# A gated graph scan: zeros in the column data instead of a mask, coefficients scaled once, copies moved from GpSimd and VectorE to ScalarE

### Which function is being tuned?

```python
dinv = where(d != 0, 1 / d, 0)          # d = sum(adj, -1)
norm_adjT = swapaxes(adj, 1, 2) * dinv[:, :, None]
def step(h, i):
    x = h_e[:, i]
    x_par = einsum('bj,bjd->bd', norm_adjT[:, i], h)
    r, z = split(x @ W_ioux.T + b_ioux + x_par @ W_iouh.T + b_iouh, 2, axis=1)
    r, z = sigmoid(r), sigmoid(z)
    hc = tanh(x @ W_coux.T + b_coux + x_par * r @ W_couh.T + b_couh)
    h_new = z * x_par + (1.0 - z) * hc
    h = update(h, i, h_new)             # later nodes see the new row
    return h, None
out = layernorm(x + scan(step, x, arange(512)))
```

### Which lines change?

The host puts zeros into `adj_cols` where the mask had them, so the mask, VectorE's multiplication by it and its semaphore go, and TensorE waits for the transfer. The coefficients are multiplied by `dinv` once, on 64 partitions, stored to `pairs_dv` and loaded from there. The features and the first coefficients of a block are loaded before the gap between blocks. `by_node`, the copy of a finished group (`keep`) and the normalisation of the ends move to ScalarE; GpSimd prepares it for two ends at a time, in twice as many slots, and stores two ends with one transfer. VectorE's wait for GpSimd's update stands one product later.

```diff
     # sync
+            sp.dma_start(pairs[0][0:NU, :], adj_pairs).then_inc(raw_ld, 16)
+            sp.dma_start(dv[0][0:NU], dinv).then_inc(raw_ld, 16)
+            sp.wait_ge(pairs_scaled, SUB - 1)
+            sp.dma_start(pairs_dv, pairs[0][0:NU, :]).then_inc(pairs_st, 16)
+            sp.wait_ge(pairs_st, 16)
...
+            for blk in range(2 * SUPER):
+                sp.wait_ge(own_done, blk * NS + 1)
+                sp.dma_start(feats[:], x3T[blk]).then_inc(feats_ld, 16)
+                sub_loads(blk * NS)
+                sp.wait_ge(h_done, blk * BLK + 1)
+                for g in range(NO):
+                    if g >= 2:
+                        sp.wait_ge(blk_full, blk * NO + g - 1)
+                    if g == 2:
+                        sp.dma_start(feats0, x3T0[blk]).then_inc(feats_ld, 16)
+                    sp.dma_start(cols[g % 2], adj_cols[blk, g]).then_inc(cols_ld[g % 2], 16)
+                for s in range(1, NS):
+                    sub_loads(blk * NS + s)
     # tensor, products
-                pe.wait_ge(cols_masked, hi * NO + g + 1)
+                pe.wait_ge(cols_ld[g % 2], 16 * (hi * (NO // 2) + g // 2 + 1))
     # scalar
+            def by_node(k):
+                s = k % NS
+                act.wait_ge(own_done, k + 1)
+                if s == 0:
+                    act.wait_ge(feats_ld, 32 * (k // NS) + 32)
+                src = feats0 if s == 0 else feats[:, :, :, (s - 1) * SUB:s * SUB]
+                nc.scalar.activation(featq[:], src.rearrange("p c b q -> p c q b"), ACT.Copy).then_inc(featq_done, 1)
...
+                        if s < NS - 2:
+                            by_node((it * 2 + hf) * NS + s + 2)
+                        else:
+                            keep()
...
                             nc.scalar.activation(newrows[:, s, :, :].rearrange("p g d -> p (g d)"), T[:],
                                                  ACT.Copy).then_inc(rows_done, 1)
+                        if s < NS - 2:
+                            keep()
+                    def end_norm(p):
+                        act.wait_ge(rstd_done, ((it * 2 + hf) * NE // 2) + p + 1)
+                        for g in (2 * p, 2 * p + 1):
+                            y, scale, shift = (end_of(t, g)[:, 0] for t in (newrows, rs2, nb2))
+                            for b in range(EB):
+                                nc.scalar.activation(y[:, b, :], y[:, b, :], ACT.Identity, bias=shift[:, b:b + 1],
+                                                     scale=scale[:, b:b + 1]).then_inc(norm_done, 1)
...
+                        if g >= 3 and g % 2:
+                            end_norm((g - 3) // 2)
+                        if g == NE - 4 and not (final and hf):
+                            by_node((it * 2 + hf + 1) * NS)
                         if g >= 3 and g % 2 and not (final and hf):
                             evacuate(it * 2 + hf + 1, (g - 3) // 2)
+                    end_norm(NE // 2 - 1)
     # gpsimd: coefficients, by_node and the copy to sums are gone
-                                if 2 <= q <= 5:
-                                    coefficients(hf, s + 1, max(0, 2 * q - 5), 2 * q - 3)
     # vector, node
-                        if q >= 1:
-                            dve.wait_ge(bg_done, it * NBG + i * (SUB - 2) + q)
                         dve.wait_ge(gate_done, 6 * N0 + 5)
                         settle(1)
                         step(nc.vector.tensor_tensor(bc[:, 0, :], bv[:, 0, :], g_c[:, 0, :], ALU.mult))
                         settle(1)
+                        if q >= 1:
+                            dve.wait_ge(bg_done, it * NBG + i * (SUB - 2) + q)
                         step(nc.vector.tensor_tensor(av, av, sums[:, :, :, s * SUB + q + 1], ALU.add))
     # vector, ends
-                        if g >= 1:
-                            end_norm(hf, g - 1)
-                        if g == 1 and more:
-                            mask_columns(*nxt, 0)
-                        if g % 2 and more and g // 2 + 1 < NO:
-                            mask_columns(*nxt, g // 2 + 1)
     # layouts
+    for k in range(K):
+        for i in range(BLK):
+            at = k * BLK % P
+            cols[k, :, at:at + i, :, k * BLK // P, i] = 0
```

More of the change, by code:

```diff
@@ L616, in _, with gated_scan @@
             nc.vector.tensor_tensor(rsT[0:R], zero[0:R], nonzero[0:R], ALU.mult).then_inc(rsT_full, 1)
-def gated_scan(nc, x3, x3T, x3T0, dinv, adj_cols, adj_pairs, adj_diag, Wx_iou, Wh_iou, Wx_co, Wh_co,
+def gated_scan(nc, x3, x3T, x3T0, dinv, pairs_dv, adj_cols, adj_pairs, adj_diag, Wx_iou, Wh_iou, Wx_co, Wh_co,
                b_ioux, b_iouh, b_coux, b_couh, out):
@@ L643, in gated_scan @@
     RD, RY = 4, 4
+    NU = N // SUB
     def pair_at(j):
@@ L666, in gated_scan @@
         ident = sb("ident2", [P, P])
-        mask = [sb(f"mask{h}", [P, BLK]) for h in range(2)]
         select = sb("select", [P, GB])
-        mhalf = sb("mhalf2", [P, EB])
+        mhalf = sb("mhalf2", [P, 2, EB])
         pairs = [sb(f"pairs{k}", [P, NPAIR * NB]) for k in range(2)]
@@ L694, in gated_scan, with end_of @@
         rs2 = sb("rs2", [P, RY, EB])
+        nb2 = sb("nb2", [P, RY, EB])
         colsf = [newrows[:, NS - 4:NS - 2, :, :].rearrange("p s g d -> p (s g d)"), sel[:].rearrange("p r g q b -> p (r g q b)")]
         cols = [c.rearrange("p (b t i) -> p b t i", b=OB, t=NT) for c in colsf]
-        def yrow(k):
-            return newrows[0:BLK, k, :, :]
+        def end_of(t, g, n=1):
+            lo = g // RY % 2 * BLK
+            return t[lo:lo + BLK, g % RY:g % RY + n]
         def ps(name):
@@ L734, in gated_scan @@
         rx_done, xp_done, h_done = sem("rx_done"), sem("xp_done"), sem("h_done")
-        bg_done, av_done, scaled = sem("bg_done"), sem("av_done"), sem("scaled")
+        bg_done, scaled = sem("bg_done"), sem("scaled")
         rows_full, rows_done = sem("rows_full"), sem("rows_done")
@@ L738, in gated_scan @@
         sel_full, sel_used = sem("sel_full"), sem("sel_used")
-        blk_full, blk_evac, cols_masked = sem("blk_full"), sem("blk_evac"), sem("cols_masked")
+        blk_full, blk_evac = sem("blk_full"), sem("blk_evac")
+        raw_ld, pairs_scaled, pairs_st = sem("raw_ld"), sem("pairs_scaled"), sem("pairs_st")
         end_full, y_done, copied = sem("end_full"), sem("y_done2"), sem("copied")
@@ L742, in gated_scan @@
         d_step, p_step = sem("d_step"), sem("p_step2")
-        stored = sem("stored")
-        pool_gate, dve_gate = sem("pool_gate2"), sem("dve_gate2")
-        pe_gate, sp_gate = sem("pe_gate"), sem("sp_gate")
         NST = 2 * BLK
@@ L754, in gated_scan @@
         NBG = 2 * NS * (SUB - 2)
-        DPER, PPER = 944, 346
+        DPER, PPER = 912, 254
         block = ctx.enter_context(nc.Block())
@@ L766, in _, with sub_loads @@
                     sp.dma_start(dst[:, 4:6], b.rearrange("(c p) -> p c", p=P)).then_inc(w_ld, 16)
[L767 to L778, removed]
+            sp.dma_start(pairs[0][0:NU, :], adj_pairs).then_inc(raw_ld, 16)
[3 more added lines that the diff above has]
+            sp.wait_ge(pairs_st, 16)
+            def sub_loads(u):
+                    k = u % 2
+                    if u >= 2:
+                        sp.wait_ge(bg_done, (SUB - 2) * (u - 1))
+                        sp.wait_ge(xp_done, 2 * SUB * (u - 1))
+                    sp.dma_start(pairs[k][:], pairs_dv[u].partition_broadcast(P)).then_inc(sub_ld[k], 16)
                     sp.dma_start(dv[k][:], dinv[u].partition_broadcast(P)).then_inc(sub_ld[k], 16)
@@ L783, in sub_loads @@
                             [SUB, GB, SUB])).then_inc(sub_ld[k], 16)
[L785 to L800, removed]
+            for blk in range(2 * SUPER):
[11 more added lines that the diff above has]
+                    sub_loads(blk * NS + s)
             for k in range(RY):
-                sp.wait_ge(out_st[k], 16 * (2 * SUPER * NE // RY))
+                sp.wait_ge(out_st[k], 16 * (SUPER * NE // RY))
         @block.tensor
@@ L806, in _ @@
             pe.wait_ge(w_ld, 16 * 8)
-            pe.wait_ge(setup, 9)
+            pe.wait_ge(setup, 5)
             pe.sem_inc(own_done, 1)
@@ L943, in superblock @@
                     pe.wait_ge(kept, (it * 2 + hf) * NS + NS)
-                    pe.sem_inc(pe_gate, 1)
                     for g in range(NE):
@@ L980, in _ @@
             act.sem_inc(copied, 1)
-            act.wait_ge(setup, 9)
+            act.wait_ge(setup, 5)
             def evacuate(hi, g):
@@ L993, in _ @@
                     load_states(g + 3)
+            by_node(0)
             def superblock(it, final):
                 for hf in range(2):
+                    by_node((it * 2 + hf) * NS + 1)
                     for s in range(NS):
@@ L1008, in superblock, with keep @@
                                                      bias=bias[:, m:m + 1]).then_inc(gate_done, 1)
-                        if s >= NS - 2:
+                        def keep():
```

(114 more changed lines are left out.)

### Where does the old version spend its time?

The page is one execution under the profiler, slowest core; times in us unless marked ns, Lnnn a source line. Parts: engine busy times, 40 slices in busy tenths (PEclk is TensorE's granted clock), DMA queues, the critical chain, the costliest instruction groups (busy, mean ns, idle before and its releaser), DMA issues.

```text
span 4907.6 us, 118112 instructions
## 1 busy us (share of the span) xinstructions
PE 4229.7 (86%) x45025; PEld 3097.5 (63%) x45025; DVE 2454.3 (50%) x9191; ACT 1393.4 (28%) x4299; POOL 1739.8 (35%) x3144
## 2 busy tenths in 40 slices
PE   7998999999999999999859789797988979789796
PEld 5555555556565565655547677676776767677674
DVE  3444444444444444444415555555555555565556
ACT  2222222222222222222114333243332424333243
POOL 1111111111111111111116466464655646466465
PEclk9999999999999999999979999898999989999898
DMA  2111011110111111111061210212102020110201
GB/s 87 30 30 43 26 43 30 30 43 31 37 30 30 43 34 34 30 30 43 13 218 29 65 40 18 87 24 82 28 23 83 24 81 24 61 49 19 87 24 24
DMA packets 271630, 221.70 MB, mean 45 GB/s; under 512 B 171232, under 2 KB 231264, under 8 KB 270176
## 3 DMA queue, kind: packets, MB, share of 16 engines
q1 hardware_dynamic: 248160, 182.17, 12.8%
q0 software_dynamic: 6144, 16.79, 1.6%
q10 hardware_dynamic: 16896, 16.78, 1.1%
HBM read 165.29 MB, written 50.40 MB: 44 GB/s over the span
## 4 chain that ended last, share of the span: by engine, by line
PE 27%; DVE 7%; POOL 5%; issue 3%; ACT 3%; DMA 3%; SPq 1%; ACTq 1%; DVEq 0%; POOLq 0%
PE A L813 9%; PE X L819 5%; PE B L813 4%; PE Z L813 4%; DMA newrows<-in_adj_cols 2%; POOL bgt L1128 2%; POOL sums L1131 2%; PE A L819 2%; PE Z L819 2%; PE B L819 2%; DVE newrows L1307 1%; ACT T L1006 1%; DVE bc L1245 1%; DVE T L1247 1%; DVE xz L1252 1%
## 5 line engine op out<-in xcount | busy, mean ns | idle before, releaser
L239 PE MATMUL O<-w,hT 128*128 128x256 f32 x2048 | 466.1, 381 | 25.9 <-ACT hT L333 25.9
L222 PE MATMUL HP<-w,agg 128*128 128x512 f32 x1024 | 456.9, 594 | 12.1 <-ACT agg L338 12.1
L239 PEld LDWEIGHTS O<-w,hT 128*128 128x128 f32 x2048 | 386.5, 190 | 125.6 <-issue 77.3
L1128 POOL TENSOR_TENSOR bgt<-pairs,newrows 128x192 f32<-128x192 f32 (+5 forms) x768 | 298.9, 389 | 456.6 <-DVE newrows L1260 419.5
L813 PE MATMUL A<-xz,wh_iou 128*64 128x64 f32 x4096 | 291.2, 234 | 132.4 <-DVE xz L1252 105.6
L519 DVE TENSOR_TENSOR hb<-HP,b1r 128x512 f32<-128x512 f32 x256 | 176.9, 691 | 452.9 <-PE HP L222 452.9
L452 POOL TENSOR_SCALAR ve<-mv 128x4 f32<-128x4 f32 x96 | 21.9, 228 | 1018.0 <-DVE mv L553 1018.0
L813 PEld LDWEIGHTS A<-xz,wh_iou 128*64 128x64 f32 x4096 | 205.1, 136 | 276.7 <-DVE xz L1252 229.4
L813 PE MATMUL A<-newrows,state 128*64 128x64 f32 x4096 | 175.8, 268 | 205.6 <-ACT state L1027 134.9
L1006 ACT ACTIVATE A<-A,bias 128x32 f32<-128x32 f32 x512 | 134.2, 262 | 757.4 <-PE A L813 757.4
L446 POOL TENSOR_SCALAR rr<-ss 128x1 f32<-128x1 f32 x128 | 57.9, 452 | 802.4 <-ACT sqj L345 802.4
(11 more groups left out here) (139 smaller groups left out, 9004.0 us busy)
## 6 DMA issues: line engine op xcount, KB each, us to landing
adj_in<-in_adj SPq DMA_DIRECT2D x32, 1024.0 KB, 5.5
pairs<-in_adj_pairs SPq DMA_DIRECT2D x64, 448.0 KB
x_in<-in_x SPq DMA_DIRECT2D x32, 512.0 KB, 6.3
x<-xa SPq DMA_DIRECT2D x32, 512.0 KB, 3.0
state<-x ACTq DMA_DIRECT2D x32, 512.0 KB, 10.6
newrows<-in_adj_cols SPq DMA_DIRECT2D x32, 512.0 KB, 4.1
sel<-in_adj_cols SPq DMA_DIRECT2D x32, 512.0 KB, 4.5
out<-newrows POOLq DMA_DIRECT2D x128, 128.0 KB, 2.4
```

The lines of the kernel that those rows point to most:

```text
L222: last = nc.tensor.matmul(HP[q][:], agg[s][:, c, t * P:t * P + P], w1[:, c, q * 512:q * 512 + 512], start=(c == 0), stop=(c == DC - 1))
L239: last = nc.tensor.matmul(O[t % 2][:, 0:D], lhsT, rhs, start=(k == 0), stop=(k == len(pairs) - 1))
L1128: step(nc.gpsimd.tensor_tensor(bgt[:, d, :, 0:m].rearrange("p (g b) m -> p g b m", b=GB), c.rearrange("p (g b) m -> p g b m", b=GB), h, AL ...
```

### How long did it take before?

| what | us |
|---|---|
| median of 3 runs | 4903.31 (4902.1 to 4911.16) |
| profiled execution's own time | 4909.49 |
| its span | 4907.6 |
| PE busy | 4229.7 (86%) |
| DVE busy | 2454.3 (50%) |
| POOL busy | 1739.8 (35%) |
| ACT busy | 1393.4 (28%) |

### What was predicted before the run?

The prediction took the gated scan to be bound mostly between blocks, where TensorE waits for masked columns. Gaps 126 us plus blocks 20 minus start 5 gave about 141 us less: 4762 us, range 4715 to 4815.

### Faster or slower?

New time over old: 0.9617, so faster.

The changed kernel takes 4718.49 us (4716.13 to 4721.83, 4 runs); the kernel before, 4906.7 us over 4 runs. The ratio is 0.9617, 95% interval 0.96 to 0.9634: 188 us less. The profiled execution has a span of 4717.8 us. The time lies inside the range that was forecast, near its lower end; 141 us less had been forecast.

The account below looks back on a forecast made before the run.

Parts of the forecast that it names:

- The mask in VectorE's order: Gaps between blocks: with zeros in the data the mask is gone and the column transfer releases TensorE directly; not sized alone.
- The order of the loads: Gaps between blocks: features and coefficients load before the gap, not ahead of the third column load; not sized alone.
- the new cycle of two parts: Gaps: only TensorE's work remains, 5.3 + 3.95 + 2.5, about 12 us per cycle; saves about 126 us over seven gaps.
- Inside the blocks: VectorE does one more product (0.192 us) before waiting for GpSimd's update; some 20 of 32.2 us expected back.
- Start and tail: Start of the scan: scaling coefficients once, with store and reload before the first columns, costs about 5 us; tail not counted.
- The other side: ScalarE's new copies and normalisations hold up each of 64 groups by 2 us, eating the gaps' gain: about 4910 us.

### Why was the prediction right, and where it was too small?

The main cause: the gaps between the blocks of 64 nodes, in which TensorE computes the next block's sums, shrank from 551.1 to 370.2 us in all, 181 of the 188 us. In a gap TensorE works through eight parts of 128 matmuls, and a cycle is the time from one even part to the next. Two things made the gaps long: a mask that VectorE applied to the columns of each part, and loads issued ahead of the third column load. The mask alone, taken from the kernel before, shortened the gaps by 92 us, and put back into the changed kernel it lengthened them by 63; the loads put back lengthened them by 82. The two are about equal in weight; put back one at a time they make 146 of the 181 us, and both together cost the rest on top. Everything else in the change is worth about 6 us in the gaps: that is what separates the kernel with the mask alone taken out (458.9 us) from the changed kernel with the loads put back (452.7 us). The loads moved alone in the kernel before were not measured.

**The mask in VectorE's order.** Forecast: with it gone, the column transfer releases TensorE directly. Right. With zeros in the data and nothing else, the kernel before went from 4907.17 to 4810.17 us. Put back into the changed kernel, where nothing needed it (it multiplied by ones), the multiplication made 4778.16 us of 4718.49, 60 more. It takes 0.4 us, eight times per gap; the price is the wait for the transfer ahead of it, 6.5 us at once in one gap, behind which VectorE's additions for the finished nodes queue, and TensorE needs their result for its next even part.

**The order of the loads.** Forecast: the features and coefficients are loaded ahead of the gap and no longer ahead of the third column load, and the first cycle of 26 us ends with that and the mask. Right; most of that cycle was the loads, as with the mask alone taken out it was still 21.5 us in the mean of the seven gaps, against 25.5 before and 10.0 after. With these loads put back, the changed kernel took 4809.89 us, 91 more: the third column load was issued 9.7 us after the first load of the row, and TensorE stood idle for 10.4 us. In the kernel before, that load took 8.36 us from issue to landing, against 4.02 us for the next in the same gap. The Trainium skill, "DMA: Bandwidth & Descriptors", section "Issuing engines are not separate DMA queues", says that transfers run on the same 16 DMA engines and interleave, whichever engine started them. The traces agree: over those 8.36 us the 16 engines moved about 1.9 MB (232 GB/s), of which the load has 0.5 MB, and with the loads put back they were busy for a share of 0.91 of the 10.4 us of idle time.

**The step that was mis-sized: the new cycle of two parts.** Forecast: 5.3 + 3.95 + 2.5, about 12 us, hence 126 us in the gaps. Measured in the first gap: 3.88 + 3.88 + 2 x 0.99 of transposes, 9.8 us (9.9 in the mean of all 21 cycles), and 181 us in the gaps. The 5.3 us was read as the length of an even part. It was the length at a granted clock of 0.72 (0.65 to 0.72 over the first three even parts), between the 1.2 and 2.4 GHz levels, after TensorE had waited for data; the odd part right behind it was at 1.00 and took 3.95 us for as many matmuls. The two lengths stood side by side among the rows and were not questioned. The transposes, summed from busy time, also overlap: 0.99 us between two parts, not 1.25. Over the seven gaps the three cycles went from 375.1 to 208.7 us, 166 us less where 126 had been forecast. The even parts (1.4 us in each of 21 cycles, about 29 us) and the transposes (about 0.5 us, 11 us) make that 40, by estimate.

**The step that was left out: the time ahead of the first product.** The other 15 us of the missing 55 lie outside the three cycles, and 13.4 of them ahead of the gap's first product: from VectorE's last write for a block to that product it took 49.2 us in seven gaps, and takes 35.8. There the mask stood too, behind a normalisation, and the first product starts 0.11 us behind the mask's end. Timeline of the kernel before:

```profile
2781.71 0.81 DVE L1286 TENSOR_SCALAR newrows<-newrows,mv,rs 64x256 f32<-64x256 f32 x2
...
2782.45 0.42 DVE L1205 TENSOR_TENSOR newrows<-newrows,mask 128x256 f32<-128x256 f32 x1
...
2782.98 5.30 PE L813 MATMUL A<-newrows,state 128*64 128x64 f32 x128 [3.53 <-issue]
```

With the mask alone taken out it was 37.3 us. The rest of the gaps, the last pair of parts and what follows it, gave 1 us.

**The clock.** That the length of the even parts is the clock, and that it costs time by itself, was shown on the kernel before: extra matmuls in TensorE's idle time, which nothing uses, cut the time at 1.2 GHz in the gaps from 201 to 10 us, brought the even parts of the first gap to 3.9 to 4.0 us, and made the kernel 26 us faster (4881.41 against 4907.17) though they only added work. The Trainium skill, "TensorE: Matmul & The Clock Gate", section "Loop structure matters more than you think", gives a long wait for a transfer between matmuls as a way to lose the clock; the traces agree: a granted clock of 0.59 over the part behind the 10.4 us of idle time, and 1.00 over the first gap of the changed kernel, where no such wait is left.

**Inside the blocks.** Forecast: 20 us from VectorE's later wait and a relieved GpSimd. Measured: 4.5 us. VectorE's wait for GpSimd's addition to `sums` did fall, from 32.2 to 18.9 us, as the wait now stands behind one more product. But on the chain little changed. Timeline of one node before the change and, in the second fence, after it:

```profile
2883.78 0.96 POOL L1131 TENSOR_TENSOR sums<-sums,bgt 128x384 f32<-128x384 f32 x1
...
2884.77 0.19 DVE L1245 TENSOR_TENSOR bc<-T,g_c 128x32 f32<-128x32 f32 x1 [0.48 <-POOL sums L1131]
...
2884.88 0.25 DVE L1247 TENSOR_TENSOR T<-T,sums 128x64 f32<-128x64 f32 x1
```

```profile
2864.55 0.95 POOL L1123 TENSOR_TENSOR sums<-sums,bgt 128x384 f32<-128x384 f32 x1
...
2864.99 0.19 DVE L1206 TENSOR_TENSOR bc<-T,g_c 128x32 f32<-128x32 f32 x1
...
2865.60 0.27 DVE L1210 TENSOR_TENSOR T<-T,sums 128x64 f32<-128x64 f32 x1 [0.42 <-POOL sums L1123]
```

From GpSimd's end to the start of the addition it was 0.14 us with the product between (2884.74 to 2884.88), and it is 0.10 us without it (2865.50 to 2865.60). Behind the product, which lasts 0.192 us, the addition started after only 0.11 us, and the longer time from GpSimd's end to the first operation behind the wait (0.10 us in place of 0.03) took most of that back. The mean step from node 0 to node 1 of a group went from 3.443 to 3.415 us. From first to last node, a group became 0.12 us shorter in the mean, about 8 us over the 64 groups; about 3 us were lost between the groups, as told below.

**Start and tail.** Forecast: 5 us lost for scaling once; the tail was not counted. Measured: 8.2 us lost up to node 0 (2557.9 to 2566.1 us). The kernel before with zeros for the mask alone, which has neither the masks nor the scaling ahead of the first block, came to node 0 at 2550.8 us, so scaling, store and reload, all ahead of the first columns, cost about 15 us there, and the masks gave back some of it. These are single executions, and kernels with the same start lie up to 5.5 us apart. The tail behind the last node gave 12.6 us. Of that, 7.8 is the normalisation on ScalarE: with it put back on VectorE the kernel took 4728.83 us and the tail 46.0 in place of 38.2. For the other 4.8, GpSimd's work on two ends at a time and the larger stores remain, which were not tried alone.

**The other side.** Forecast as the way to be wrong: ScalarE's new copies hold up each group by 2 us. It did not come so, as the time inside the blocks fell by 4.5 us, but it is there in small, once per block. Behind the first group, the copy of the features waits for TensorE and stands ahead of the copy that the next group needs (timeline of the changed kernel, ScalarE alone):

```profile
2856.54 1.16 ACT L993 ACTIVATE featq<-feats 128x512 f32<-128x512 f32 x1 [0.70 <-PE B L817]
2857.60 0.59 ACT L1036 ACTIVATE newrows<-T 128x512 f32<-128x512 f32 x1
```

The step from the first group's last node to the second group's first went from 6.37 to 6.82 us in the mean of the eight blocks, 3.6 us in all; at the other six steps between groups it stayed within 0.03 us. That the copy is the cause is read from the trace and was not tried alone. With the loads put back the step was 7.28 us, 3.7 us more in eight blocks, and that kernel's blocks took 1747.5 us, hardly less than the 1747.8 of the kernel before.

**What the number owes to chance.** The time fell into the range, but with errors on both sides: 55 us too little for the gaps and 13 us for the tail, 15 us too much inside the blocks, and 3 us too little loss at the start.

### What carries over to other kernels?

When an engine that works in order waits for a transfer, ask what stands behind it: here a multiplication of 0.4 us cost 9 us per gap when it was put back, and saved 13 when it alone was removed, through its wait and the work queued behind it. Before a TensorE duration goes into a sum, read the granted clock of its stretch; if the same matmuls take 5.5 us in one place and 3.95 us in another, the change that removes the idle time also gives back that difference. And load early what shares the way with a transfer on the chain: eleven loads issued just ahead of such a transfer cost 91 us.

### What did the runs show that was not expected?

- Work added in idle time made the kernel faster: 23 more calls per gap, 26 us less. The same idea with 37 calls made it 22 us slower, since each 128x512 call in f32 is two entries in the trace and took 0.86 us (20.60 us for 24), not the 0.59 us of the mean row of another line. The fit to the idle time decides.
- Moving the normalisation off VectorE (11 us in the first gap, 34.5 against 23.7) brought no gain in the gaps: 370.5 us with it on VectorE, 370.2 without. Its gain is where no product runs beside it.
- A wait moved behind one short vector operation gained 0.04 us at the node shown, not the operation's 0.192 us.
